# Later normalisation slots, 112 instead of 128 columns, and five biases as a weight row in a three-layer cross-attention kernel

### What is the reference?

```python
# long attention of one layer, per head h (20, 8 and 20 heads)
q = x @ wq;  k = ctx @ wk;  v = ctx @ wv
s = q_h @ k_h.T * scale                      # 56 x 1500
out_h = softmax(s) @ v_h
x = concat(out_h) @ wo + bo + x              # bo: a bias of 160
# short attentions likewise, each with its own wo and bias
# first and last layer: x = (a * gelu(gate)) @ w2 + b2 + x,  [a, gate] = layer_norm(x) @ w1 + b1
```

### Which lines change?

Four things are done together. (1) The reciprocals are taken at slot 13 of a half and not 10, the multiplies begin at slot 19 and not 15 and stand 2 or 4 slots apart and not 1; some steps of `pre`, `queries` and `post` get more room before them, and the lanes end 4 slots before the end and not 3. In the middle layer, the lane that starts at `POST` starts at 20 of 24 and not 16. (2) Key projections and scores of the short attentions of the first and last layers work on 56 tokens of each sequence and not on 64 columns, so 112 columns a matmul and not 128. (3) Five of eight biases are a 97th or 81st row of the weights of another matmul of the same accumulation, whose other operand has a row of ones there. (4) The broadcast goes to 112 partitions and not 96; the multiply covers 97, so that the row of sums becomes ones.

```diff
-        w_n = sb("w_n", [DC, 20, D])
+        w_n = sb("w_n", [DC + 1, 20, D])
-        xT = sb("xT", [HF, 2, 2, S])
+        xT = sb("xT", [HF + 1, 2, 2, S])
...
-        rb = (pT[0:DC, 0:20 * T], w_area[0:DC, 3840:3840 + 8 * T], w_area[0:DC, 3840:3840 + 20 * T])
+        rb = (pT[0:112, 0:20 * T], w_area[0:112, 3840:3840 + 8 * T], w_area[0:112, 3840:3840 + 20 * T])
...
-            "pre": ((40, 3, {4: 1, 7: 0.5, 8: 3, 10: 1, 14: 1.5, 16: 3, 18: 2, 22: 2, 27: 2, 30: 1, 34: 1, 35: 0.5, 37: 1,
-                             38: 1.5, 39: 2, 40: 4.5}), (29, 3.5, {5: 2, 15: 1.5, 22: 0.5, 23: 2}), (20, 2.5, {2: 3, 6: 1.5, 7: 0.5, 9: 2, 11: 0.5, 15: 1, 19: 2, 20: 1})),
-            "queries": ((7, 1, {7: 3}), (3, 3, {}), (7, 1, {7: 2})),
+            "pre": ((40, 3, {4: 1, 7: 0.5, 8: 3, 10: 1.5, 14: 1.5, 16: 3, 18: 2, 22: 2, 27: 2.5, 30: 1.5, 34: 1, 35: 0.5, 37: 1,
+                             38: 1.5, 39: 2, 40: 4.5}), (29, 3.5, {5: 2, 15: 1.5, 22: 0.5, 23: 2}), (20, 2.5, {2: 3, 6: 1.5, 7: 0.5, 9: 2, 11: 0.5, 13: 1, 15: 1, 19: 2, 20: 1})),
+            "queries": ((7, 1, {1: 2, 7: 3}), (3, 3, {1: 1}), (7, 1, {1: 2, 7: 2})),
...
-            "post": ((15, 3, {6: 1, 14: 1}), (2, 1.5, {}), (15, 3, {6: 1.5})),
+            "post": ((15, 3, {1: 1, 6: 1, 14: 1}), (2, 1.5, {1: 1}), (15, 3, {1: 0.5, 6: 1.5})),
...
-        POST = 16
-        TAIL = 3
+        RECIP = 13
+        POST = 20
+        APART = (4, 2, 4)
+        TAIL = 4
...
-                    lanes = [lane([part("pre", side.pre, At(t.ph + 1, 0, ahead=True))], POST + 4.0)]
+                    lanes = [lane([part("pre", side.pre, At(t.ph + 1, 0, ahead=True))], POST + 6.0)]
...
-                sp.dma_start(rb[t.ph], recs_d[0:1, 0:n].broadcast_to([DC, n])).then_inc(sg["rb_loaded"].sem, 16)
+                sp.dma_start(rb[t.ph], recs_d[0:1, 0:n].broadcast_to([112, n])).then_inc(sg["rb_loaded"].sem, 16)
...
-                    mm(r, ones[DC:DC + 1, :], rows[t.ph][:, D * bias:D * bias + D], start=True, stop=False)
-                    both(r, lambda i: xT[:, i, :, :], lambda i: w[:, i, :], first=False).then_inc(*sig("rm_psum"))
+                    both(r, lambda i: xT[0:HF + i, i, :, :], lambda i: w[0:HF + i, i, :]).then_inc(*sig("rm_psum"))
...
-                            z = both(C(0, 128, 0, 128 * j, 128), lambda i: l1_w[w][:, i, 128 * j:128 * j + 128],
-                                     lambda i: hT[:, i, :, :])
+                            each = slice(0, T if w else S)
+                            z = both(C(0, 128, 0, 128 * j, 128).rearrange("p (b s) -> p b s", b=2)[:, :, each],
+                                     lambda i: l1_w[w][:, i, 128 * j:128 * j + 128], lambda i: hT[:, i, :, each])
...
-                            z = mm(C(S * b, S, 0, 128 * j, 128), qo3[:, j, S * b:S * b + S],
-                                   kb1[:, b, 2 * j:2 * j + 2, :], start=True, stop=True)
+                            z = mm(C(S * b, S, 0, 128 * j, 128).rearrange("p (e s) -> p e s", e=2)[:, :, 0:T],
+                                   qo3[:, j, S * b:S * b + S], kb1[:, b, 2 * j:2 * j + 2, 0:T], start=True, stop=True)
...
-                            z = mm(C(S * b, S, 0, 640 * o + S * h0, S * (h1 - h0)), q_small[:, o, b, :],
-                                   kb3[:, o, b, h0:h1, :], start=True, stop=True)
+                            z = mm(C(S * b, S, 0, 640 * o + S * h0, S * (h1 - h0)).rearrange("p (h s) -> p h s", s=S)[:, :, 0:T],
+                                   q_small[:, o, b, :], kb3[:, o, b, h0:h1, 0:T], start=True, stop=True)
...
-                    if t.ph != 1:
-                        mm(r, ones[DC:DC + 1, :], rows[t.ph][:, D * (2 - t.ph // 2):D * (3 - t.ph // 2)], start=True, stop=False)
                     for h in range(t.heads):
-                        z = mm(r, uT[0:DC, h, :, :], w_n[:, h, :], start=(t.ph == 1 and h == 0), stop=(h == t.heads - 1))
+                        k = DC + (t.ph != 1 and h == 0)
+                        z = mm(r, uT[0:k, h, :, :], w_n[0:k, h, :], start=(h == 0), stop=(h == t.heads - 1))
...
-                    yield 10
+                    yield RECIP
                     dve.wait_ge(*got("su_loaded", t, 16 * (b + 1)))
                     V.reciprocal(srec[:, 0:tiles], srec[:, 0:tiles]).then_inc(*sig("rec_ready"))
                     for g, (h0, n) in enumerate(t.groups):
-                        yield POST - 1 + g
+                        yield POST - 1 + (APART[t.ph] if b else 2) * g
                         if g == 0:
                             dve.wait_ge(*got("rb_loaded", t, 16 * (b + 1)))
-                        u = uT[0:DC, h0:h0 + n, b, 0:T]
-                        z = V.tensor_tensor(u, u, rb[t.ph][:, T * h0:T * (h0 + n)].rearrange("p (h s) -> p h s", h=n),
+                        u = uT[0:DC + 1, h0:h0 + n, b, 0:T]
+                        z = V.tensor_tensor(u, u, rb[t.ph][0:DC + 1, T * h0:T * (h0 + n)].rearrange("p (h s) -> p h s", h=n),
                                             ALU.mult)
```

More of the change, by code:

```diff
@@ L267, in side_banks @@
             return E if t.ph == 1 and not t.ahead else C
-        N_CONSTS = 13
+        N_CONSTS = 14
         MAX_TILES = ((9, 125), (4, 112), (9, 125))
         l0_wq = w_s[0:HF, 0:320].rearrange("p (a n) -> p a n", a=2)
-        l0_wout = w_s[0:HF, 320:640].rearrange("p (a n) -> p a n", a=2)
+        l0_wout = w_s[0:HF + 1, 320:640].rearrange("p (a n) -> p a n", a=2)
         l0_wk = [w_s[0:DC, 640:800], w_s[0:DC, 800:960]]
@@ L281, in xattn_stack @@
         l3_w = [w_o[0:HF, 320 * i:320 * i + 320].rearrange("p (a n) -> p a n", a=2) for i in range(3)]
-        l3_o = w_o[0:HF, 960:1280].rearrange("p (a n) -> p a n", a=2)
+        l3_o = w_o[0:HF + 1, 960:1280].rearrange("p (a n) -> p a n", a=2)
         l1_wo = w_o[:, :].rearrange("p (j n) -> p j n", j=10)
@@ L327, in other_loads @@
         def other_loads(ph):
-            r = [(rows[ph][:, D * i:D * i + D], a[n].rearrange("(o n) -> o n", o=1)) for i, n in enumerate(BIAS[ph])]
+            places = {"L1_xattn_bo2": w_n[DC:DC + 1, 0, :], "L3_xattn_o2_b": w_n[DC:DC + 1, 0, :],
+                      "L0_xattn_b_out": w_s[HF:HF + 1, 480:640], "L2_xattn_b_out": w_s[HF:HF + 1, 480:640],
+                      "L3_xattn_o1_b": w_o[HF:HF + 1, 1120:1280]}
+            r = [(places[n] if n in places else rows[ph][:, D * i:D * i + D], a[n].rearrange("(o n) -> o n", o=1))
+                 for i, n in enumerate(BIAS[ph])]
             for i, (g, b) in enumerate(LN[ph]):
@@ L331, in other_loads @@
             if ph == 0:
-                r += [(l0_wq, halves(a["L0_xattn_w_q"])), (l0_wout, halves(a["L0_xattn_w_out"])),
+                r += [(l0_wq, halves(a["L0_xattn_w_q"])), (l0_wout[0:HF, :, :], halves(a["L0_xattn_w_out"])),
                       (l0_wk[0], a["L0_xattn_w_k_dis"]), (l0_wk[1], a["L0_xattn_w_k"]),
@@ L337, in other_loads @@
             if ph == 1:
-                r += [(hm32, hmask32), (l0_wq, halves(a["L2_xattn_Wq"])), (l0_wout, halves(a["L2_xattn_Wout"])),
+                r += [(hm32, hmask32), (l0_wq, halves(a["L2_xattn_Wq"])), (l0_wout[0:HF, :, :], halves(a["L2_xattn_Wout"])),
                       (l2_wqca, a["L2_xattn_Wq_ca"]), (l2_wkca, a["L2_xattn_Wk_ca"]), (l2_wvca, a["L2_xattn_Wv_ca"])]
@@ L341, in other_loads @@
                 r += [(l3_w[0], halves(a["L3_xattn_q1"])), (l3_w[1], halves(a["L3_xattn_k1"])),
-                      (l3_w[2], halves(a["L3_xattn_v1"])), (l3_o, halves(a["L3_xattn_o1_w"]))]
+                      (l3_w[2], halves(a["L3_xattn_v1"])), (l3_o[0:HF, :, :], halves(a["L3_xattn_o1_w"]))]
             if ph != 1:
@@ L778, in project @@
                 @staticmethod
-                def project(t, m, w, bias, bank):
+                def project(t, m, w, bank):
                     pe.wait_ge(*got("ot_ready", t, m + 1))
                     r = side_banks(t)(0, 128, bank, 0, D)
-                    mm(r, ones[DC:DC + 1, :], rows[t.ph][:, D * bias:D * bias + D], start=True, stop=False)
-                    both(r, lambda i: xT[:, i, :, :], lambda i: w[:, i, :], first=False).then_inc(*sig("rm_psum"))
+                    both(r, lambda i: xT[0:HF + i, i, :, :], lambda i: w[0:HF + i, i, :]).then_inc(*sig("rm_psum"))
                 @staticmethod
@@ L819, in pre_0 @@
                         both(C(0, HF, 1, 128 * o, 128), lambda i: l0_wq[:, i, HF * o:HF * o + HF],
-                             lambda i: xT[:, i, :, :])
+                             lambda i: xT[0:HF, i, :, :])
                         kk = C(0, HF, 2, 128 * o, 128).rearrange("p (b w s) -> p b w s", b=2, w=2)
@@ L848, in pre_0 @@
                     yield 14
-                    side.project(t, 0, l0_wout, 0, 2)
+                    side.project(t, 0, l0_wout, 2)
                     yield 16
@@ L975, in pre_1 @@
                     yield 28
-                    side.project(t, 1, l0_wout, 0, 1)
+                    side.project(t, 1, l0_wout, 1)
                 @staticmethod
@@ L1010, in pre_2 @@
                     yield 17
```

(19 more changed lines are left out.)

### What does the profiler show before the change?

The page is one execution under the profiler, slowest core; times in us unless marked ns, Lnnn a source line. Parts: engine busy times, 40 slices in busy tenths (PEclk is TensorE's granted clock), DMA queues, the critical chain, the costliest instruction groups (busy, mean ns, idle before and its releaser), DMA issues.

```text
span 6135.7 us, 92602 instructions
## 1 busy us (share of the span) xinstructions
PE 5702.6 (93%) x34384; PEld 4684.0 (76%) x34384; DVE 2809.0 (46%) x5170; ACT 3107.8 (51%) x7280; POOL 3112.7 (51%) x3472
## 2 busy tenths in 40 slices
PE   7999999999999999988999999799999999999998
PEld 5777777778778877776666666588888878888887
DVE  1444444444444444434555555354444554444452
ACT  1445554545455545553445454256555555555554
POOL 0444444444444444463556555166555655555565
PEclk8899999999999999997899999599999999999998
DMA  2000000000000000000001011000000000000000
GB/s 55 12 16 16 16 13 15 16 16 15 16 15 12 13 16 11 16 20 19 27 24 32 25 29 41 8 19 16 18 16 15 20 18 19 16 15 18 15 19 10
DMA packets 84429, 114.48 MB, mean 19 GB/s; under 512 B 42814, under 2 KB 64682, under 8 KB 83978
## 3 DMA queue, kind: packets, MB, share of 16 engines
q1 hardware_dynamic: 83978, 108.56, 6.1%
HBM read 104.06 MB, written 4.46 MB: 18 GB/s over the span
## 4 chain that ended last, share of the span: by engine, by line
PE 68%; DVE 14%; ACT 8%; DMA 6%; issue 3%; POOL 2%; POOLq 0%; ACTq 0%; SPq 0%; DVEq 0%
PE ps_c L689 13%; PE ps_s L1128 6%; PE ps_c L1070 6%; PE ps_u L1143 5%; PE ps_s L1130 5%; PE ps_s L1129 5%; DVE mpiece L1452 5%; PE ps_u L1144 5%; PE ps_u L1145 5%; PE ps_c L1089 3%; ACT p L1819 2%; DMA w_area<-recs 2%; ACT p_hi L1821 2%; DMA sums<-uT 1%; DMA srec<-sums 1%
## 5 line engine op out<-in xcount | busy, mean ns | idle before, releaser
L1608 POOL TENSOR_TENSOR p_lo<-p,p_hi 125x448 fp32r<-125x448 f32 (+2 forms) x2688 | 2718.8, 1020 | 2292.3 <-ACT p_hi L1821 1626.0
L1819 ACT ACTIVATE p<-ps_s 125x448 f32<-125x448 f32 (+2 forms) x2688 | 1326.1, 493 | 2086.0 <-PE ps_s L1130 1903.5
L1821 ACT ACTIVATE p_hi<-ps_s 125x448 fp32r<-125x448 f32 (+2 forms) x2688 | 1316.0, 490 | 0.0
L1452 DVE TENSOR_REDUCE mpiece<-ps_c 125x1 f32<-125x500 f32 (+1 forms) x1984 | 1234.7, 668 | 105.2 <-PE ps_c L1070 98.2
L1128 PE MATMUL ps_s<-q_hi,ctxT_hi 105*125 105x448 f32 (+3 forms) x2688 | 1010.5, 376 | 38.1 <-ACT p_hi L1821 17.8
L1070 PE MATMUL ps_c<-ctxT_hi,q_hi 96*125 96x500 f32 (+1 forms) x2112 | 856.4, 432 | 132.6 <-DVE mpiece L1452 114.8
L1143 PE MATMUL ps_u<-p_hi,ctx_hi 125*97 125x448 f32 (+2 forms) x2688 | 975.9, 363 | 3.7 <-ACT uT L1809 2.7
L1129 PE MATMUL ps_s<-q_lo,ctxT_hi 96*125 96x448 f32 (+2 forms) x2688 | 934.8, 348 | 0.0
L1130 PE MATMUL ps_s<-q_hi,ctxT_lo 96*125 96x448 f32 (+2 forms) x2688 | 932.1, 347 | 0.0
L1144 PE MATMUL ps_u<-p_hi,ctx_lo 125*96 125x448 f32 (+2 forms) x2688 | 924.9, 344 | 0.0
L1145 PE MATMUL ps_u<-p_lo,ctx_hi 125*97 125x448 f32 (+2 forms) x2688 | 923.4, 344 | 0.0
(11 more groups left out here) (231 smaller groups left out, 6002.7 us busy)
## 6 DMA issues: line engine op xcount, KB each, us to landing
ctx_raw<-in_ctx SPq DMA_DIRECT2D x96, 562.5 KB
pT<-recs SPq DMA_DIRECT2D x32, 420.0 KB, 3.3
w_area<-recs SPq DMA_DIRECT2D x32, 420.0 KB, 3.2
w_area<-recs SPq DMA_DIRECT2D x32, 168.0 KB, 3.3
cs<-in_ctx SPq DMA_DIRECT2D x192, 6.0 KB, 3.0
x_between<-x_out SPq DMA_DIRECT2D x32, 80.0 KB
x_in<-x_between SPq DMA_DIRECT2D x32, 80.0 KB
w_area<-in_L_xattn_wq SPq DMA_DIRECT2D x2, 800.0 KB, 5.8
```

What stands on the lines that cost most here:

```text
L1452: z = V.tensor_reduce(mpiece[0:wide, k, r:r + 1], C(0, wide, n % banks(t), 0, PIECE), AX.X, ALU.max)
L1608: P.tensor_tensor(p_lo[0:kp, k % 3, 0:w], p32[0:kp, k % 2, 0:w], p_hi[0:kp, k % RING, 0:w].bitcast(F32), ALU.subtract).then_inc(*sig("pl_r ...
L1819: A(p32[0:kp, k % 2, 0:w], ps_s[0:kp, k % 2, 0:w], ACT.Exp, scale=DH[t.ph] ** -0.5)
L1821: A(p_hi[0:kp, k % RING, 0:w], ps_s[0:kp, k % 2, 0:w], ACT.Exp, scale=DH[t.ph] ** -0.5)\
```

### How long did it take before?

| what | value |
|---|---|
| median of 3 runs | 6163.31 us (6159.48 to 6168.51) |
| the profiled execution's own time | 6137.53 us |
| its span | 6135.7 us |
| TensorE busy | 5702.6 us (93%) |
| VectorE busy | 2809.0 us (46%) |
| ScalarE busy | 3107.8 us (51%) |
| GpSimd busy | 3112.7 us (51%) |
| mean granted TensorE clock | 0.947 |
| first and last multiply of `uT` in the first layer | at 275.4 and 2764.2 us |

### What was expected?

TensorE, busy 93% of the span, was taken to set the time in the steady stretches; 30 + 26 + 7 + 70 - 10 = 123 us, from 6163 to about 6040 us; predicted 6035 us, range 5975 to 6095.

### Did it help?

Faster: a run takes 3.1% less time than it did.

The changed kernel takes 5963.77 us (median of 4 runs, 5960.02 to 5968.61) against 6161.4 us beside it: a ratio of 0.9685, 95% interval 0.9661 to 0.971. The profiled execution took 5963.19 us, against 6137.53 us for the profiled one of before, which was at the fast end of its kernel's runs.

What follows compares the result with a forecast made beforehand.

Steps and rivals of the forecast that it cites:

- five bias matmuls a pair: In 16 pairs, 160 bias records leave TensorE: 44 us shown, 30 us counted because the next matmul inherits some start.
- narrower columns: Going from 128 to 112 columns saves 26 us in key projections and first-layer scores, at most 7 in last-layer scores.
- TensorE's waits for the maxima: TensorE waits 115 us for maxima held up behind VectorE's stalls; later reciprocals and spread multiplies return 70 us.
- cost in the middle layer: The middle layer's closing lane gets 4 slots of 24 instead of 8, pressing its short steps together: 10 us charged.
- the stall that it named: VectorE sits still 124 us for sums and 113 us for broadcast reciprocals; maxima come late and TensorE waits 115 us.
- the term of the slots: Later reciprocals and multiplies return 70 us of TensorE's waits for the maxima, less 10 us charged in the middle layer.
- The terms of the removed work: Work leaving TensorE: 30 us for biases, 26 us for key projections and first-layer scores, 7 us for last-layer scores.
- cover VectorE's mean waits: Moving the reciprocal 3 slots and the multiplies 4 covers VectorE's mean waits of 2.4 and 2.3 us.
- Spreading: Multiplies spread apart on VectorE let reductions run in between; no separate size, within the 70 us of maxima waits.
- The wider broadcast: The broadcast's 16 further partitions cost little, as the later slot hides them; no figure given.

### Why was the prediction too high?

The forecast was 6035 us, from a sum of 30 us for five bias matmuls a pair, 33 us for narrower columns, 70 us of TensorE's waits for the maxima, and 10 us of cost in the middle layer. The kernel took 5963.77 us. The direction was right, and so was the stall that it named; the term of the slots was too small by half, for it priced a wait by its length alone and had nothing for the room given to other steps. The terms of the removed work were off as well, and cancelled.

**The main cause is the later slots, and the price of a wait was put too low.** With the later slots alone, the kernel took 0.9791 of the time before, 128 us less (118 to 139), where the forecast had 60 for them: 70 of waits, less 10 in the middle layer. VectorE's program put the reciprocals and multiplies at slots at which their round trips through DRAM had not ended, so VectorE stood still with row maxima queued behind, and TensorE idled for a buffer. The forecast counted that idle time of TensorE, 70 of 115 us, and this was near: with the slots alone the wait for the maxima went from 114.8 to 53.0 us, 62 us less. (The forecast took the later slots to cover VectorE's mean waits; they did so in part, and its waits for the sums and for the broadcast went from 236.5 to 143.0 us together.) What it left out is what comes after the idle. In the trace of before, an idle of 2.83 us is followed by a stretch with a granted clock of 0.50, that is 1.2 of 2.4 GHz, in which nine matmuls are issued in 3 us and not 17 or 18. This happened once or more in most pairs. Shorter waits were followed by it too: in nine pairs of the first layer the closing projection took 7.38 and not 5.70 us, half clock standing in it, behind a wait of 1.04 us and a bias matmul of one row. With the slots alone the same 34,384 matmuls were busy for 68.6 us less (5702.6 to 5634.0), at a mean clock of 0.963 for 0.947. The Trainium skill, "TensorE: Matmul & The Clock Gate", Part 1, says that the throttled state is the default and that activity releases the throttle; the drop to 0.50 behind the idle agrees.

The mean clock prices it: what a stretch at half clock loses is half its length, so the loss over the span is (1 - 0.947) x 6135.7 = 325 us before and (1 - 0.963) x 6011.2 = 222 us with the slots alone. That is 103 us, an upper bound, for TensorE also idles at half clock, in the set-up of layers above all; the busy time's 68.6 us is what its records show. Most of the 103 us lies in the steady loops: 0.02 of the 2200 and 1800 us in which the clock went from 0.98 to 1.00 is an estimate of 80 us. The trace before showed the sign of it, a clock of 0.98 and not 1.00 in steady stretches of the first and last layers, and the forecast did not read it.

**The test by one layer.** With the last layer's reciprocals and multiplies put back to the old slots in the changed kernel, the time rose by 71 us to 6035.01 us (87 us by the ratios to the kernel before); the clock in the last layer's steady stretch fell from 1.00 to 0.98, while the first layer's stayed at 1.00. The wait for the maxima rose by 36 us and the span by 59.8 us. So in the last layer the stall brings the half clock with it, with everything else as changed.

**The removed work was sized nearly right in sum, by two errors that cancel.** All work changes with the old slots gave a ratio of 0.9874, 77 us (61 to 93), against 63 forecast.
- For the biases the forecast took 30 of the 44 us that their groups show, as the next matmul would inherit the start of the accumulation. It did not: at full clock a pair's bias and closing projection took 6.13 to 6.17 us, and 5.61 or 5.67 us with the bias as a row of weights, so the bias matmul's whole time went. With the biases alone changed the kernel took 47 us less (31 to 63). The closing projection's busy time fell from 201.7 to 186.7 us in that run, and from 201.7 to 187.9 us with the later slots alone and the biases kept: both took away the half clock that stood in it.
- For the columns it took 26 us in the first layer and 7 in the last. The last layer's scores fell by 6.8 us (58.8 to 52.0), as said; the first layer's scores by 9.9 us (79.1 to 69.2); but the key projections by next to nothing: their group with the queries', 1,280 records, went from 164.5 to 164.2 us. Its weight loads of 128 columns were busy for 156.9 us over 1,280 records, or 0.123 us each, as against 0.128 us for each matmul; the 0.108 us taken as the price at 112 columns came from a group with weights of 96 columns. That the weight loads pace them is argued from these rows, not tried. Together the columns' groups show 17 us where 33 were counted.

**The pressed middle layer did not pay its price.** Its closing lane got 4 slots of 24 where it had 8, charged with 10 us. From the long half-clock stretch at the middle layer's set-up to the one at the last layer's set-up are 1126 us in the trace of before and 1106 us with the slots alone. Its clock stayed low, 0.93 in the steady stretch of the changed kernel against 0.94; what made it shorter was not looked into.

**Spreading and room.** The slots of the reciprocals and multiplies alone gave a ratio of 0.9843, 96 us; the room given to other steps, with the lanes' ends, brought the other 32 us of the slots, and the forecast had no term for it. What it did is seen at the closing projection: without the room a wait of 1.04 us stood before it, 14.6 us in all, and it cost 202.3 us; with the room the wait was gone and it cost 187.9 us. What spreading the multiplies gave by itself was not tried.

**The wider broadcast** to 112 partitions was not tried by itself. Its loads took 3.6 us from issue to landing in the first and last layers, where they took 3.3 and 3.2 us; the multiplies now stand later than that. What it costs stays open.

What stays open is how the 77 us of the work divide: the groups show 47 us of busy time for the biases (44 of their own, 3 of the short projections behind them), 17 for the columns, and 16 of half clock that no longer stands in the closing projection; the biases alone measured 47 us, with 63 at the end of the interval (single runs from 6081 to 6113 us). The columns alone were not tried.

### What carries over to other kernels?

When TensorE sets the time, price each of its waits behind another engine by its length and by the stretch of half clock that may follow it: read the granted clock of the steady stretches, and if it is 0.98 and not 1.00, look for the idle and the small matmuls before each drop. A group of matmuls that gets cheaper by a change is first to be read at one clock, before its price is put down to the change. An engine that waits in program order for a round trip holds up all that is queued behind it; place the waiting instruction a few slots later than the trip takes, and spread what comes after it. A saving of columns is to be priced from a group with weights of the same width.

### What was not expected of the hardware?

An idle of 2.83 us of TensorE was followed by a clock of 0.50 for about 3 us, during which the next score matmuls started 0.37 us apart and not 0.20 to 0.21. A wait of 1.04 us could be enough where a bias matmul of a single row stood behind it: in nine of 16 pairs the closing projection then ran in part at 0.50 and took 7.38 us for 5.70. Taking out the one-row matmul and keeping the wait, or the wait and keeping the matmul, each left none of the nine. Why it takes both stays open. Moving columns from 128 to 112 saved nothing, 164.5 to 164.2 us, where the weights had 128 columns and 80 rows, but 9.9 of 79.1 us where they had 64 columns and 128 rows.
